# Last scan of a four-layer kernel: the next tile's decay factors made ahead of a gelu, in SBUF, and the skip products ahead of a block's first weighing

## The chip, the cores and the metric

The kernel runs on one core of a Trainium2 chip. The metric is the device time of one execution in microseconds (us). The kernel before has a median of 882.67 us over three runs (880.59 to 884.23).

## The reference, cut to what matters

The program is four layers of `x = x + s * silu(g)`, each with a mixer `s` and a feed-forward `g`. The change lies in the last layer: `s` is a selective scan (Mamba), `g` a mixture of 8 experts of which each token takes two.

```python
# x: (8, 256, 128), flattened to 2048 tokens; D_INNER 256, D_STATE 16
u, z = split(x @ W_in); uc = silu(causal_conv(u))
dt_r, B, C = split(uc @ W_x); dt = softplus(dt_r @ W_dt + b_dt); A = -exp(A_log)
dA = exp(dt[..., None] * A)                    # decay factors
h = dA * h + (dt * uc)[..., None] * B          # scan over time, 16 states a channel
y = (h * C).sum(states) + uc * D               # weighing, sum, skip
s = (y * silu(z)) @ W_out
# experts: each expert e has 256 slots
hid = gelu(expert_inputs[e] @ w1[e]);  out[e] = hid @ w2[e]
```

## The kernel before, in words

In the last layer the scan is cut into 64 tiles of 128 channels x 1024 tokens (`TILES3`: two halves of the tokens, two blocks of channels, 16 states). Sixteen tiles of one half and one channel block are a block here. Each engine has its own program in written order, and semaphores tie them together. For tile i:

- SP loads the row of B for this state, spread over 128 partitions, into one of four buffers (`b_row`, L2135).
- GpSimd (POOL) multiplies it by `dt * uc` into one of four buffers `dbu` (L2099, `dbu(i)` below). Between the products it also issues scatters of tokens (L2058, tiles 0 to 13), small steps on the rows of B and C (L2070 to L2078, tiles 20 to 29) and, from tile 28 on, four scatters of an expert's output after every fourth product (L2089).
- ScalarE (ACT) makes the decay factors: one Exp from SBUF into the PSUM pair `dA_ps` (L1906). There is one such buffer, so the Exp of tile i waits until scan i-1 has read it.
- VectorE (DVE) runs the scan (L2020): `hst = dA * state + dbu`, one input in PSUM and one in SBUF. It then weighs the tile before (`weigh(i - 1)`, L2027: times the row of C, which lies in PSUM).
- TensorE (PE) spreads the next row of C into PSUM (`c_row`, L1654), adds the weighed tile into `y` in PSUM by an identity product (L1763), and does a piece of the experts. At a block's first tile it first opens `y` with the skip product `uc * D` (`skip`, L1660).

DVE's order is scan(i), weigh(i-1), scan(i+1), weigh(i). Behind the scan of a new block's second tile it has one more product, `gate_y` (L2033), of the block before.

The experts ride on the same tiles. At tiles 22, 26, ... 50 ("gelu tiles") ScalarE, right after its Exp, loads the gelu table, runs the gelu of an expert (L1880 to L1883) and loads the exp table again. The Exp of the next tile stands behind that. At the end (from tile 56) TensorE combines the experts' outputs, which SP fetches back after all scatters (L2170).

The order of waits at the two places of the change, ahead of it:

```python
for i, (hf, n, cb) in enumerate(TILES3):          # ACT
    if i: act.wait_ge(M["scan"], i)               # scan i-1 is done
    act.activation(dA_ps, ..., ACT.Exp, ...)
    experts(i)                                    # table, gelu, table
for i, (hf, n, cb) in enumerate(TILES3):          # PE
    pe.wait_ge(M["hc"], i + 1)                    # tile i is weighed
    c_row(*TILES3[i + 1][0:2])
    if n == 0: skip(hf, cb)
```

Of the kernel before, what the change touches and what calls it, by code (L numbers as in the profile page):

```python
# [12 lines left out]
ALU = mybir.AluOpType  # L13
ACT = mybir.ActivationFunctionType
# [34 lines left out]
STATE = 16  # L49
E3, CAP, HB3 = 8, TOK // 8, 4  # L50
# [4 lines left out]
HALF = TOK // 2  # L55
# [32 lines left out]
def build(nc, x_in, pack0, packc, pack1, pack1f, pack2, far_keys, spread, onehot, wint, pack3, ew1, ew2, out):  # L88
    C0, N0 = columns(PACK0)
    with ExitStack() as ctx:  # L90
# [49 lines left out]
        def take(n):  # L140
            nonlocal o
            o += n
            return arena[:, o - n:o]
# [62 lines left out]
        def chunk(t, c):  # L206
            return t[:, c * CH:(c + 1) * CH]
# [313 lines left out]
        def pair(n):  # L521

            return ps[:, 2 * n:2 * n + 2, :].rearrange("p b n -> p (b n)")
# [962 lines left out]
        def blocks3(t):  # L1486
            return t.rearrange("p (c n) -> p c n", c=NB)
        uc, sz, dt3, du = (blocks3(take(NB * TOK)) for _ in range(4))
# [17 lines left out]
        hst = [take(HALF) for _ in range(2)]  # L1506
        dbu = [take(HALF) for _ in range(4)]
        b_sb = [gate[:, i * HALF:(i + 1) * HALF] for i in range(2)] + [take(HALF) for _ in range(2)]
        dA_ps = pair(2)
        hc = [band_f[:, i * HALF:(i + 1) * HALF] for i in range(2)]  # L1510
        b_dram = nc.dram_tensor("b_dram", (STATE, TOK), F32, kind="Internal").ap()


        TILES3 = [(hf, n, cb) for hf in range(2) for cb in range(NB) for n in range(STATE)]
        NTL = len(TILES3)

        XE_SLOT, UP_SLOT, UP_STEP, MIX_SLOT = 14, 18, 4, 56
        EARLY = 18
        OUT_SLOT = 52
        SCATTERS = [(t, k) for t in range(NT) for k in range(2)]  # L1520
# [47 lines left out]
        def l3_pe(pe):  # L1568
            M = S3
# [16 lines left out]
            def project_x(bank, c):  # L1586
                pe.wait_ge(M["uc"], 2 * c + 2)
                for k in range(NB):
                    mm = pe.matmul(ps[0:64, bank, :], W3("W_x")[:, k * 64:(k + 1) * 64], uc[:, k, c * CH:(c + 1) * CH],
                                   start=(k == 0), stop=(k == NB - 1))  # L1590
                mm.then_inc(M["x_ps"], 1)
# [59 lines left out]
            def c_row(hf, n):  # L1651
                for j in range(2):
                    t0 = hf * HALF + j * CH
                    mm = pe.matmul(ps[:, 6 + j, :], sel3[:, STATE + n, :], bc_parts[:, t0:t0 + CH], start=True, stop=True)  # L1654
                mm.then_inc(M["c_ps"], 1)

            def skip(hf, cb):
                for j in range(2):
                    t0 = hf * HALF + j * CH
                    pe.matmul(ps[:, j, :], dD[:, cb, :], uc[:, cb, t0:t0 + CH], start=True, stop=True)  # L1660
# [52 lines left out]
            def experts(i):  # L1713
                if OUT_SLOT <= i < OUT_SLOT + 2:
                    if i == OUT_SLOT:
                        pe.wait_ge(M["eo_sb"], E3)
                        pe.wait_ge(M["yz"], NB)
                    project_out(3 - (i - OUT_SLOT), i - OUT_SLOT)
                if XE_SLOT <= i < XE_SLOT + NCH:
                    to_features(i - XE_SLOT)  # L1720
                e, at = (i - UP_SLOT) // UP_STEP, (i - UP_SLOT) % UP_STEP
                if i >= UP_SLOT and e < E3:
                    if at < 2:
                        up(e, at)
                    elif at == 3:
                        down(e, 0)
                        down(e, 1)
                if MIX_SLOT <= i < MIX_SLOT + NT // 2:
                    combine(2 * (i - MIX_SLOT))
                    combine(2 * (i - MIX_SLOT) + 1)  # L1730

            def late_dt(i):
                if i == 1:
                    pe.wait_ge(M["dtr"], NCH)
                    project_dt(2, 2, 0)
                    project_dt(3, 2, 1)
                elif i in (5, 6):
                    pe.wait_ge(M["plus"], i)
                    project_dt(i - 3, 3, i - 5)
                elif i == XE_SLOT:  # L1740
                    pe.wait_ge(M["plus"], 2 * NCH)
# [8 lines left out]
            pe.wait_ge(M["conv"], 8)  # L1750
            project_x(3, 3)
            for i, (hf, n, cb) in enumerate(TILES3):
                pe.wait_ge(M["hc"], i + 1)
                if i + 1 == NTL // 2:
                    pe.wait_ge(M["bc_pool"], 2)
                if i + 1 < NTL:
                    c_row(*TILES3[i + 1][0:2])
                if n == 0:
                    if i:
                        pe.wait_ge(M["yz"], i // STATE)  # L1760
                    skip(hf, cb)
                for j in range(2):
                    mm = pe.matmul(ps[:, j, :], ident, hc[i % 2][:, j * CH:(j + 1) * CH],  # L1763
                                   start=False, stop=True, skip_group_check=True)
                mm.then_inc(M["y"], 1)
                late_dt(i)
                experts(i)
# [7 lines left out]
        def l3_act(act):  # L1775
            M = S3
# [13 lines left out]
            def silu_conv(c):  # L1790
                for k in range(NB):
                    act.wait_ge(M["conv"], 2 * c + k + 1)
                    act.activation(uc[:, k, c * CH:(c + 1) * CH], dt3[:, k, c * CH:(c + 1) * CH], ACT.Silu).then_inc(M["uc"], 1)
# [63 lines left out]
            def late_sizes(i):  # L1857
                if i < 2:
                    keep_x(2 + i, 2 + i)
                elif i in (5, 6, 8, 9):  # L1860
                    c, k = (2, i - 5) if i < 7 else (3, i - 8)
                    size_dt(2 + k, 2 * c + k + 1, c, k)
                elif 10 <= i < 14:
                    log1p_exp((i - 6) // 2, ((i - 10) % 2,))
# [33 lines left out]
                if i % 2 == MIX_SLOT % 2 and 0 <= c < NCH:  # L1898
                    evict_g(c)

            for i, (hf, n, cb) in enumerate(TILES3):
                if i:
                    act.wait_ge(M["scan"], i)
                if n == 0:
                    act.wait_ge(M["dtq"], i // STATE + 1)
                act.activation(dA_ps, dt3[:, cb, hf * HALF:(hf + 1) * HALF], ACT.Exp,  # L1906
                               scale=negA[:, cb * STATE + n:cb * STATE + n + 1]).then_inc(M["dA"], 1)
                if i == 0:
                    act.preload_act_table_set("silu_and_others")
                    silu_conv(2)  # L1910
                    silu_conv(3)
                    act.preload_act_table_set("natural_log_exp_and_others")
                late_sizes(i)
                if OUT_SLOT + 4 <= i < OUT_SLOT + 6:
                    c = i - OUT_SLOT - 4
                    act.wait_ge(M["o_ps"], c + 1)
                    act.activation(chunk(o_half, c), ps[:, 3 - c, :], ACT.Copy).then_inc(ROWS3["o_sb"], 1)
                if i == NTL - 1:
                    act.preload_act_table_set("silu_and_others")
                    act.wait_ge(M["dbu"], NTL)  # L1920
                    for c in range(NCH // 2):
                        act.wait_ge(M["g_ps_out"], c + 1)
                        act.activation(chunk(gate, c), chunk(g_raw, c), ACT.Silu).then_inc(M["g_sb"], 1)
                experts(i)
            for i in range(NTL, NTL + 4):
                experts(i)
        def l3_dve(dve):
            M = S3
# [86 lines left out]
            def scan(i):  # L2015
                dve.wait_ge(M["dA"], i + 1)
                dve.wait_ge(M["dbu"], i + 1)
                if i >= 2:
                    dve.wait_ge(M["hc"], i - 1)
                dve.tensor_tensor_scan(hst[i % 2], dA_ps, dbu[i % 4], 0.0, ALU.mult, ALU.add).then_inc(M["scan"], 1)  # L2020

            def weigh(i):
                dve.wait_ge(M["scan"], i + 1)
# [26 lines left out]
        def l3_pool(pool):  # L2050
# [4 lines left out]
            def dispatch(n):  # L2055
                t, k = SCATTERS[n]
                pool.wait_ge(M["xt_sb"], t // 4 + 1)
                pool.indirect_dma_start(out=exp_in[k], out_offset=bass.IndirectOffsetOnAxis(ap=idx_s[:, k, t:t + 1], axis=0),  # L2058
                                        in_=x_nat[:, t, :], in_offset=None, bounds_check=SLOTS - 1,
                                        oob_is_err=False).then_inc(M["scat"], 16)  # L2060

            for n in range(EARLY):
                dispatch(n)
# [29 lines left out]
            for i, (hf, n, cb) in enumerate(TILES3):  # L2093
# [5 lines left out]
                pool.tensor_tensor(dbu[i % 4], du[:, cb, hf * HALF:(hf + 1) * HALF], b_sb[i % 4], ALU.mult).then_inc(M["dbu"], 1)  # L2099
                if EARLY + i < len(SCATTERS):  # L2100
                    dispatch(EARLY + i)
                if i in (13, 18):
# [318 lines left out]
```

## Time and profile before

| | before |
|---|---|
| median of three runs | 882.67 us |
| span of the profiled execution | 883.8 us |
| last scan, first scan tile to the end of the span | 621.7 to 883.8 us |
| PE / DVE / ACT / POOL busy, share of the span | 83% / 76% / 56% / 43% |
| granted TensorE clock, mean | 0.911 |

The profile is of one execution; its span is 1.1 us above the median of the runs. It runs from the first to the last instruction, and the page gives no other time for this execution. Shares of busy time are means over four layers with different limits; the change is read from the stretch after 621.7 us, where rows are shown in order of time. A tile's number is found by counting the 64 rows of L2020 from 621.67 us on: scan(22) starts at 711.08, scan(33) at 753.66, scan(63) at 865.61. In timeline rows, "x2" merges neighbours of one kind, and the brackets give the engine's idle time ahead of the row and what ended it.

### The profile page before, as it was taken

The page shows a single profiled execution, that of the slowest core. Times are in us where ns is not written, and L with a number is a line of the kernel's source. Part 1 is how long each engine was busy: PE and PEld are TensorE (multiplying, and loading weights), DVE is VectorE, ACT ScalarE, POOL GpSimd, SP SyncE. Part 2 cuts the span into 40 slices and gives each one's busy share as a digit, 9 for nine tenths or more (in the row PEclk, how much of TensorE's full clock was granted, in tenths as well). Part 3 has the DMA queues.
Part 4 walks back from the last instruction along what each step waited for, and adds up shares of the span by engine and source line. Part 5 has one row for each costly group of instructions (what it writes and reads, how often), then busy time and mean ns, then how long its engine had stood idle before and what let it go on. Part 6 is the DMA issues. An engine that isn't in the chain of part 4 may idle for free.

```text
span 883.8 us, 13365 instructions
## 1 busy us (share of the span) xinstructions
PE 730.7 (83%) x4706; PEld 365.7 (41%) x4720; DVE 674.3 (76%) x1330; ACT 498.7 (56%) x726; POOL 381.3 (43%) x378
## 2 busy tenths in 40 slices
PE   6986886888879995887999998994876788888887
PEld 2333642333336663432444443451222344444444
DVE  3988378799945663778898943488898898989996
ACT  5796353777764442562566663558353355554464
POOL 0000205466753552420100000017997998999960
PEclk9997796899998996795999998988699899999999
DMA  9500000001025114600000000204447354545451
GB/s 355 234 1 0 4 0 1 1 20 32 23 73 160 37 38 157 170 1 1 1 2 2 3 2 1 101 28 143 159 152 185 130 177 158 169 176 181 146 167 48
DMA packets 41186, 75.99 MB, mean 86 GB/s; under 512 B 8431, under 2 KB 26296, under 8 KB 40096
## 3 DMA queue, kind: packets, MB, share of 16 engines
q1 hardware_dynamic: 36800, 67.41, 23.2%
q0 software_dynamic: 4320, 7.72, 2.6%
q8 instruction: 39, 0.64, 0.3%
q14 instruction: 27, 0.22, 0.1%
HBM read 59.28 MB, written 17.01 MB: 86 GB/s over the span
## 4 chain that ended last, share of the span: by engine, by line
PE 37%; DVE 30%; ACT 15%; issue 14%; DMA 2%; SPq 1%; POOL 1%; DVEq 0%; ACTq 0%; POOLq 0%
DVE band L2027 5%; DVE arena L2020 5%; DVE ttr_out L939 4%; DVE xq L939 3%; PE ps L749 3%; DVE arena L925 3%; ACT ps L1906 2%; PE ps L1359 2%; PE ps L1342 2%; PE ps L614 2%; PE ps L295 2%; DVE arena L908 1%; PE ps L1763 1%; PE ps L727 1%; PE ps L708 1%
## 5 line engine op out<-in xcount | busy, mean ns | idle before, releaser
L2020 DVE TENSOR_TENSOR_SCAN arena<-ps,arena 128x1024 f32<-128x1024 f32 x64 | 146.6, 2291 | 21.8 <-ACT ps L1906 9.4
L816 ACT ACTIVATE arena<-ps 128x1024 f32<-128x1024 f32 x128 | 124.4, 1024 | 43.7 <-PE ps L738 27.0
L1906 ACT ACTIVATE ps<-arena,negA 128x1024 f32<-128x1024 f32 x64 | 71.5, 1118 | 101.3 <-DVE arena L2020 100.5
L1763 PE MATMUL ps<-band,w 128*128 128x512 f32 x256 | 122.7, 602 | 0.0
L925 DVE TENSOR_REDUCE arena<-ps 128x4 f32<-128x1024 f32 x64 | 76.0, 1217 | 11.5 <-PE ps L716 10.4
L2099 POOL TENSOR_TENSOR arena<-arena,gate 128x1024 f32<-128x1024 f32 x32 | 75.6, 2362 | 8.5 <-issue 5.5
L2027 DVE TENSOR_TENSOR band<-arena,ps 128x1024 f32<-128x1024 f32 x64 | 76.6, 1197 | 1.8 <-PE ps L1654 1.7
L2099 POOL TENSOR_TENSOR arena<-arena 128x1024 f32<-128x1024 f32 x32 | 75.1, 2363 | 3.7 <-DMA arena<-b_dram 2.0
L993 POOL COPY arena<-arena 128x128 f32<-128x128 f32 x32 | 8.5, 296 | 157.1 <-PE ps L749 139.3
L1654 PE MATMUL ps<-xq,sel 128*128 128x512 bf16 x115 | 36.6, 391 | 47.4 <-DVE band L2027 45.3
L749 PE MATMUL ps<-arena 128*32 128x256 f32 x1024 | 74.1, 411 | 0.8 <-ACT arena L816 0.8
L2058 POOL DMA_INDIRECT exp_in<-wf,wa x32 | 32.0, 999 | 95.3 <-DVE wa L1980 87.8
L1763 PEld LDWEIGHTS ps<-band,w 128*128 128x128 f32 x256 | 49.6, 194 | 42.8 <-issue 34.3
L727 PE MATMUL ps<-arena 32*128 32x256 f16 x512 | 51.5, 287 | 16.7 <-DVE arena L925 9.6
L716 PE MATMUL ps<-arena 32*128 32x256 f16 x512 | 52.7, 297 | 12.4 <-DVE arena L939 5.5
L1461 POOL DMA_INDIRECT e_out<-arena,band x39 | 37.9, 971 | 46.5 <-ACT arena L1410 34.7
L939 DVE CUSTOM_DVE_ANT_0 ttr_out<-ps,wf 128x256 bf16<-128x256 f32 x128 | 46.5, 420 | 7.7 <-issue 7.0
L939 DVE CUSTOM_DVE_ANT_0 xq<-ps,wf 128x256 bf16<-128x256 f32 x128 | 46.5, 420 | 6.7 <-issue 6.6
L952 POOL MEMSET arena<- 128x512 f16 x2 | 1.1, 525 | 103.7 <-DVE xT L2185 103.7
L1654 PEld LDWEIGHTS ps<-xq,sel 128*128 128x128 bf16 x128 | 8.3, 97 | 78.0 <-DVE band L2027 72.9
L749 PEld LDWEIGHTS ps<-arena 128*32 128x32 f32 x1024 | 28.1, 114 | 28.4 <-issue 15.2
L1299 POOL DMA_INDIRECT e_in<-arena,band x32 | 31.8, 994 | 10.2 <-issue 8.5
(385 smaller groups left out, 1659.9 us busy)
## 6 DMA issues: line engine op xcount, KB each, us to landing
gate<-b_dram SPq DMA_DIRECT2D x32, 512.0 KB, 3.8
arena<-b_dram SPq DMA_DIRECT2D x32, 512.0 KB, 4.3
wf<-pack1f_dram SPq DMA_DIRECT2D x1, 3076.0 KB, 14.8
wf<-bias_rows SPq DMA_DIRECT2D x1, 3072.0 KB, 15.8
exp_in<-band SPq DMA_DIRECT2D x2, 1032.0 KB, 18.8
exp_out<-band SPq DMA_DIRECT2D x2, 1024.0 KB, 20.7
e_in<-band SPq DMA_DIRECT2D x2, 1024.0 KB, 25.4
arena<-e_out SPq DMA_DIRECT2D x4, 512.0 KB, 5.8
```

The source lines that it names most:

```text
L716: mm = pe.matmul(out_[:, a:a + SEQ], q_st[h, g, (b + 1) * SEQ + qb * P:(b + 1) * SEQ + (qb + 1) * P], k_st[h, g, (b + 1) * SEQ:(b + 2) * S ...
L727: mm = pe.matmul(out_[:, a:a + SEQ], k_st[h, g, b * SEQ + kb * P:b * SEQ + (kb + 1) * P], q_b[par][h, g, :], start=(l == 1 or kb == 0), st ...
L749: mm = pe.matmul(ps[32 * h:32 * h + 32, 6, (i // 2) * SEQ:(i // 2 + 1) * SEQ], v_b[pp][:, kb, i * HH + h, :], probs[i % 2][:, h, kb, :], s ...
L816: act.activation(probs[g % 2][:, 2 * pr:2 * pr + 2, :, :].rearrange("p h k n -> p (h k n)"), PAIRS[l][("S2", i, b)], ACT.Exp).then_inc(A[" ...
L925: dve.tensor_reduce(row_max[1 - par][:, :, g, 2 * pr:2 * pr + 2].rearrange("p b h -> p h b"), PAIRS[l][("S1", i, b)].rearrange("p (h b n) ...
L939: ins = dve.tensor_tensor_reduce(ttr_outs[unit % 2][:, n, :], PAIRS[l][("S1", i, b)][:, n * SEQ:(n + 1) * SEQ], bias_q[:, g * HH + h, WIN ...
L1654: mm = pe.matmul(ps[:, 6 + j, :], sel3[:, STATE + n, :], bc_parts[:, t0:t0 + CH], start=True, stop=True)
L1763: mm = pe.matmul(ps[:, j, :], ident, hc[i % 2][:, j * CH:(j + 1) * CH], start=False, stop=True, skip_group_check=True)
L1906: act.activation(dA_ps, dt3[:, cb, hf * HALF:(hf + 1) * HALF], ACT.Exp, scale=negA[:, cb * STATE + n:cb * STATE + n + 1]).then_inc(M["dA"], 1)
L2020: dve.tensor_tensor_scan(hst[i % 2], dA_ps, dbu[i % 4], 0.0, ALU.mult, ALU.add).then_inc(M["scan"], 1)
L2027: dve.tensor_tensor(hc[i % 2], hst[i % 2], pair(3), ALU.mult).then_inc(M["hc"], 1)
L2099: pool.tensor_tensor(dbu[i % 4], du[:, cb, hf * HALF:(hf + 1) * HALF], b_sb[i % 4], ALU.mult).then_inc(M["dbu"], 1)
```

## The change

ScalarE gets a second buffer, `dA_sb`, for the decay factors. It is a quarter of `uc` in SBUF (the first half of the tokens of channel block 0), whose last reader is the skip product of tile 0; hence a wait for `y` once. At a gelu tile i, ScalarE makes the factors of tile i+1 into `dA_sb` right after those of tile i, ahead of the table load and the gelu, and scan i+1 reads them there. All other tiles keep `dA_ps`; a tile behind one that uses `dA_sb` waits for the scan two tiles back. Eight tiles use SBUF: 23, 27, ... 51. On TensorE the wait for `yz` and the two skip products of a block's first tile come ahead of the wait for the weighed tile and of the row of C.

```diff
+        dA_sb = uc[:, 0, 0:HALF]
+        GELU_TILES = [UP_SLOT + UP_STEP * (e + 1) for e in range(E3)]
+        def factors(i):
+            return dA_sb if i - 1 in GELU_TILES else dA_ps
 # TensorE
             for i, (hf, n, cb) in enumerate(TILES3):
+                if n == 0:
+                    if i:
+                        pe.wait_ge(M["yz"], i // STATE)
+                    skip(hf, cb)
                 pe.wait_ge(M["hc"], i + 1)
...
-                if n == 0:
-                    if i:
-                        pe.wait_ge(M["yz"], i // STATE)
-                    skip(hf, cb)
 # ScalarE
-            for i, (hf, n, cb) in enumerate(TILES3):
-                if i:
-                    act.wait_ge(M["scan"], i)
+            def decay(i):
+                hf, n, cb = TILES3[i]
+                last_user = max((m for m in range(i) if factors(m) is factors(i)), default=-1)
+                if last_user >= 0:
+                    act.wait_ge(M["scan"], last_user + 1)
...
-                act.activation(dA_ps, dt3[...], ACT.Exp,
+                act.activation(factors(i), dt3[...], ACT.Exp,
+            for i in range(NTL):
+                if i - 1 not in GELU_TILES:
+                    decay(i)
+                if i in GELU_TILES:
+                    if i == GELU_TILES[0]:
+                        act.wait_ge(M["y"], 1)
+                    decay(i + 1)
 # VectorE
-                dve.tensor_tensor_scan(hst[i % 2], dA_ps, dbu[i % 4], 0.0, ALU.mult, ALU.add).then_inc(M["scan"], 1)
+                dve.tensor_tensor_scan(hst[i % 2], factors(i), dbu[i % 4], 0.0, ALU.mult, ALU.add).then_inc(M["scan"], 1)
```

ScalarE's order at the first gelu tile (tile 22), before; `ps` is `dA_ps`, `wint` the gelu's output, `eo` an expert's output:

```order
430 L1906 ACTIVATE ps<-arena,negA 128x1024 x3
431 L1880 ACT_TABLE_LOAD
432 L1882 ACTIVATE wint<-ps 128x1024
433 L1883 ACT_TABLE_LOAD
434 L1906 ACTIVATE ps<-arena,negA 128x1024 x2
435 L1888 ACTIVATE eo<-ps 128x256
```

And now; `arena` as output is `dA_sb`:

```order
430 L1914 ACTIVATE ps<-arena,negA 128x1024 x3
431 L1914 ACTIVATE arena<-arena,negA 128x1024
432 L1886 ACT_TABLE_LOAD
433 L1888 ACTIVATE wint<-ps 128x1024
434 L1889 ACT_TABLE_LOAD
435 L1914 ACTIVATE ps<-arena,negA 128x1024
436 L1894 ACTIVATE eo<-ps 128x256
```

One of the two Exps behind the second table load has moved ahead of the first one, and goes to SBUF.

TensorE's order at tile 0, before (L1589 is the last projection, L1654 a row of C, L1660 the skip, L1763 the sum into `y`):

```order
1667 L1589 MATMUL ps<-arena,w 64x512 x4
1668 L1654 MATMUL ps<-xq,sel 128x512 x2
1669 L1660 MATMUL ps<-arena,dD 128x512 x2
1670 L1763 MATMUL ps<-band,w 128x512 x2
1671 L1654 MATMUL ps<-xq,sel 128x512 x2
```

And now (L1666 is the skip, L1660 the row of C):

```order
1667 L1595 MATMUL ps<-arena,w 64x512 x4
1668 L1666 MATMUL ps<-arena,dD 128x512 x2
1669 L1660 MATMUL ps<-xq,sel 128x512 x2
1670 L1769 MATMUL ps<-band,w 128x512 x2
1671 L1660 MATMUL ps<-xq,sel 128x512 x2
```

The skip and the row of C have changed places; the same holds at tiles 16, 32 and 48.

## Rows read from the trace of the kernel before

**Rows 1.** The page's costliest groups: the scan and GpSimd's product

```profile
L2020 DVE TENSOR_TENSOR_SCAN arena<-ps,arena 128x1024 f32<-128x1024 f32 x64 | 146.6, 2291 | 21.8 <-ACT ps L1906 9.4
L2099 POOL TENSOR_TENSOR arena<-arena 128x1024 f32<-128x1024 f32 x32 | 75.1, 2363 | 3.7 <-DMA arena<-b_dram 2.0
```

**Rows 2.** Waits from 620 to 884 us: engine and line waited for, total, times, longest

```profile
DVE arena L2020 <- ACT ps L1906: 9.4, 8, 1.4
```

**Rows 3.** Timeline of ScalarE at gelu tile 22: start, duration, instruction

```profile
709.88 1.12 ACT L1906 ACTIVATE ps<-arena,negA 128x1024 f32<-128x1024 f32 x1 [2.42 <-DVE arena L2020]
711.01 1.28 ACT L1880 ACT_TABLE_LOAD   x1
...
714.65 1.12 ACT L1906 ACTIVATE ps<-arena,negA 128x1024 f32<-128x1024 f32 x1
```

**Rows 4.** Timeline of VectorE: scans 21, 22, 23, 29, 33, and a weighing

```profile
707.55 2.29 DVE L2020 TENSOR_TENSOR_SCAN arena<-ps,arena 128x1024 f32<-128x1024 f32 x1
...
711.08 2.29 DVE L2020 TENSOR_TENSOR_SCAN arena<-ps,arena 128x1024 f32<-128x1024 f32 x1
713.29 1.20 DVE L2027 TENSOR_TENSOR band<-arena,ps 128x1024 f32<-128x1024 f32 x1
715.80 2.29 DVE L2020 TENSOR_TENSOR_SCAN arena<-ps,arena 128x1024 f32<-128x1024 f32 x1 [1.31 <-ACT ps L1906]
...
738.17 2.29 DVE L2020 TENSOR_TENSOR_SCAN arena<-ps,arena 128x1024 f32<-128x1024 f32 x1
...
753.66 2.29 DVE L2020 TENSOR_TENSOR_SCAN arena<-ps,arena 128x1024 f32<-128x1024 f32 x1 [0.30 <-POOL arena L2099]
```

**Rows 5.** Timeline of GpSimd: products 24, 29, 33, 36, 37, a small step, scatters

```profile
713.33 2.35 POOL L2099 TENSOR_TENSOR arena<-arena,gate 128x1024 f32<-128x1024 f32 x1
715.76 1.15 POOL L2078 TENSOR_TENSOR xq<-ttr_out,spread 32x512 bf16<-32x512 f32 x1
...
735.57 2.35 POOL L2099 TENSOR_TENSOR arena<-arena,gate 128x1024 f32<-128x1024 f32 x1
...
751.17 2.40 POOL L2099 TENSOR_TENSOR arena<-arena,gate 128x1024 f32<-128x1024 f32 x1
...
758.11 2.38 POOL L2099 TENSOR_TENSOR arena<-arena,gate 128x1024 f32<-128x1024 f32 x1
760.65 1.01 POOL L2089 DMA_INDIRECT exp_out<-eo,wa  x1 [0.16 <-issue]
...
765.50 2.37 POOL L2099 TENSOR_TENSOR arena<-arena,gate 128x1024 f32<-128x1024 f32 x1
```

**Rows 6.** Timeline of VectorE: two steps on 32 columns, both from two SBUF inputs

```profile
590.71 0.19 DVE L1979 TENSOR_TENSOR wa<-wa 128x32 f32<-128x32 f32 x1
...
698.10 2.30 DVE L2044 SCALAR_TENSOR_TENSOR wa<-wa 128x32 uint32<-128x32 f32 x1
```

**Rows 7.** Timeline of GpSimd: a scatter at 612 us, and around the second step

```profile
612.71 1.12 POOL L2058 DMA_INDIRECT exp_in<-wf,wa  x1 [0.30 <-issue]
...
697.98 2.38 POOL L2099 TENSOR_TENSOR arena<-arena,gate 128x1024 f32<-128x1024 f32 x1
700.29 2.37 POOL L2110 TENSOR_TENSOR arena<-arena 128x1024 f32<-128x1024 f32 x1
```

**Rows 8.** Groups of VectorE by shape: the first layer's scan from SBUF alone

```profile
L447 DVE TENSOR_TENSOR_SCAN arena<-arena 96x1024 f32<-96x1024 f32 x4 | 9.1, 2286 | 0.1
```

**Rows 9.** Timeline of TensorE: the skip products of tile 0

```profile
629.64 3.62 PE L1660 MATMUL ps<-arena,dD 128*128 128x512 f32 x4
```

**Rows 10.** Timeline of VectorE: weighing 2 and scan 16

```profile
636.15 1.22 DVE L2027 TENSOR_TENSOR band<-arena,ps 128x1024 f32<-128x1024 f32 x1 [1.44 <-PE ps L1654]
...
683.98 2.29 DVE L2020 TENSOR_TENSOR_SCAN arena<-ps,arena 128x1024 f32<-128x1024 f32 x1 [3.87 <-POOL arena L2099]
```

**Rows 11.** Timeline of SP's queue: the second fetch of the experts' outputs

```profile
842.55 0.51 SPq L2170 DMA_DIRECT2D s_sb<-exp_out  x1
```

**Rows 12.** Time to landing of these fetches

```profile
DMA to landing us min/median/max: 4.6/5.4/6.1
```

More of the change, by code:

```diff
@@ L1899, in experts @@
                     evict_g(c)
-            for i, (hf, n, cb) in enumerate(TILES3):
-                if i:
-                    act.wait_ge(M["scan"], i)
+            def decay(i):
[3 more added lines that the diff above has]
+                    act.wait_ge(M["scan"], last_user + 1)
                 if n == 0:
                     act.wait_ge(M["dtq"], i // STATE + 1)
-                act.activation(dA_ps, dt3[:, cb, hf * HALF:(hf + 1) * HALF], ACT.Exp,
+                act.activation(factors(i), dt3[:, cb, hf * HALF:(hf + 1) * HALF], ACT.Exp,
                                scale=negA[:, cb * STATE + n:cb * STATE + n + 1]).then_inc(M["dA"], 1)
+            for i in range(NTL):
[5 more added lines that the diff above has]
+                    decay(i + 1)
                 if i == 0:
```

## Prediction

> **What bounds the kernel now.** I read the costliest groups first. From 621.7 us on the scan is the largest group of VectorE (64 times 2.29 us), and GpSimd's product, which feeds it, is as long, 2.36 us [rows 1]. Next came the waits of that stretch: ScalarE holds up the scan 8 times for 9.4 us in all [rows 2]. Then the timelines of the engines side by side, to see which of these waits the end still feels.
>
> VectorE's pitch is 3.53 us a tile when nothing holds it (scan 21 to scan 22). From scan 22 to scan 23 it is 4.72: the row shows 1.31 us idle until ScalarE, 1.19 more than the pitch [rows 4]. ScalarE's rows say why: Exp of tile 22 at 709.88, then two table loads and the gelu, and the Exp of tile 23 only at 714.65, though scan 22, which frees the PSUM buffer, ended at 713.37 [rows 3, 4]. Of the 8 waits one is scan 1 (1.4, the longest). Six are this stall of 1.31 (scans 23, 27, 31, 39, 43, 47), and one at scan 35 is the rest, 9.4 - 1.4 - 6 x 1.31 = about 0.15, of which 0.05 is beyond the pitch: there `gate_y` (scan 33 is the second tile of a block) gives ScalarE 1.2 us more. At scan 51, behind the next `gate_y`, there is none.
>
> GpSimd is the second bound. From the product of tile 29 to that of 33 and on to 37 it goes 735.57, 751.17, 765.50 us; the last step, 14.33 us, is four products of 2.31 (751.17 to 758.11 holds three) and four scatters of 4.85 in all, with no row that waits for another engine [rows 5]. VectorE, freed of its stall, needs 4 x 3.53 = 14.12, and 14.4 as a mean with `gate_y` every sixteenth tile. Scan 33 already waits for GpSimd: its product ends at 753.57, the scan starts at 753.66 [rows 4, 5].
>
> **The change part by part.**
>
> *The stall goes.* With the factors of tile 23 made at 711.0 to 712.1, ScalarE's gelu and loads end 1.1 us later, still ahead of the Exp of tile 24, due at about 717. One Exp more in a row costs nothing there: between gelu tiles ScalarE idles 2.4 us a tile [rows 3]. Six stalls of 1.19 and 0.05 are 7.2 us. But three of the six (23, 27, 31) lie ahead of scan 33, which waits for GpSimd anyway. As GpSimd runs without a pause from scan 16's product on, a VectorE that is earlier only waits longer: those 3.6 us are lost. Kept are 39, 43, 47 and the 0.05: **-3.6 us**. For this the products must still be ready. At scan 37 (768.9) the product, begun at 765.50, is 1.0 us early [rows 5], and VectorE gains 14.33 - 14.12 = 0.2 on it per four tiles: 0.4 us are left at scan 49, and then `gate_y` adds 1.2.
>
> *The scan's second input moves from PSUM to SBUF.* In itself it costs nothing: the first layer's scan with all operands in SBUF takes 2.29 us too [rows 8]. But then GpSimd was idle. What happens beside a product of GpSimd, two small steps of VectorE show, each on 32 columns and with both inputs in SBUF. The one with GpSimd idle takes 0.19 us [rows 6]. The other, at 698.10, takes 2.30 and ends at 700.40, just behind the product of GpSimd that ran from 697.98 to 700.36 [rows 6, 7]. A weighing, with one input in PSUM, runs beside a product at 1.20 us [rows 4, 5]. So a VectorE instruction with two SBUF inputs waits until GpSimd's product has ended, and gets in before the next. Whether GpSimd waits in turn while such a scan runs, no row of before shows. Below, it waits for nothing (0); above, for the whole scan (2.29), if the first comer holds the other to its end, as the product did. I take 2.29, the mirror of the only row there is. A scatter beside VectorE steps with two SBUF inputs took 1.12 instead of about 1.0 [rows 7], so I let scatters pass.
>
> The Trainium skill, "SBUF — State Buffer", section "Who interferes with whom", says that a VectorE instruction with two SBUF inputs contends with a GpSimd instruction that reads SBUF, and that whichever starts first holds the other off to its end. The 2.30 us of the small step agrees for one direction [rows 6]; for the other no row here shows it. By the page the sum is the one with 2.29 per meeting.
>
> Where do the eight scans meet products?
> - Scan 23 is due at 711.08 + 3.53 = 714.6. Product 24 runs 713.33 to 715.68: the scan starts at 715.7, ends at 718.0 (before: 718.1), and the small step that GpSimd began at 715.76 starts then: GpSimd +2.2 [rows 4, 5]. The stall saved is spent on this wait.
> - Scan 27 is due at 715.7 + 4 x 3.53 = 729.8. Product 28 then runs to about 731.4 (4 products and small steps after 24, 2.2 late), the scan goes 731.4 to 733.7, and the next small step waits: GpSimd +4.4.
> - Product 29 thus ends at 735.57 + 2.35 + 4.4 = 742.3, and scan 29, before at 738.17, starts at 742.4. Scan 31 (749.6) waits one us for product 32, and behind that come scatters, so GpSimd loses nothing more. Scan 33: 753.66 + 4.4 = 758.1: **+4.4 us**.
> - From here the phases fall well. After product 33, 34, 35 and 36 take until 6.95 us behind it, then scatters run for 4.85. Scan 35 comes 2 x 3.53 + 1.15 = 8.2 us after scan 33, inside the scatters, and each later one (39, 43, 47, 51) is 14.1 us on, against GpSimd's 14.3. The scans meet no product, and the -3.6 us come in full.
>
> *The skip ahead.* At tile 0 its 3.62 us stand behind the first weighing [rows 9]; they move into TensorE's idle time before. Weighing 2, which sits idle 1.44 us for TensorE, comes earlier. But scan 16 idles 3.87 for GpSimd's product, and that for the fetch of a row of B that SP issues behind the scatters of tokens: nothing on this path waits for VectorE [rows 10]. So it is 0. At 16, 32 and 48 the skip goes beside a weighing (1.20 us). It takes between half of tile 0's time and all of it, 1.8 to 3.6 us, so the next row of C comes 0.6 to 2.4 us later. It is needed only behind the next scan, 2.3 us on. I take 0, near the lower end; at the upper one it would be up to 0.5 at each of the three.
>
> *The end.* The fetches of the experts' outputs follow GpSimd, so they land 4.4 us later, while VectorE is 0.8 late. The second is issued at 842.55 and takes 4.6 to 6.1 [rows 11, 12], so 851.6 to 853.1. TensorE wants it at about 850.8 (behind the sum of tile 56) and needs 3.1 us of each 3.53: it waits up to 2.3 us and the next row of C is just in time. I take 0, at most 1 us.
>
> Sum against the span: 883.8 + 4.4 - 3.6 = 884.6. The span is 1.1 above the median, so on the median **883.5 us**.
>
> **The rivals.**
> 1. *GpSimd is not held by the scan* (0 instead of 2.29). For it: no row shows it held. Against: a hold in one direction to an instruction's end. Scan 33 stays at 753.66, and 3.6 us remain: 882.67 - 3.6 = 879.1.
> 2. *GpSimd does not bind, and the two-input wait is absent.* All 7.2 us come: 875.5. Against it stand scan 33's row and the 2.30 us [rows 4, 6].
> 3. *Slower: the scatters are held as well.* The place is the scatters behind products 32, 36, ... into which scans 35 to 51 fall. If issuing one needs what the scan holds, each of these five scans costs GpSimd 2.29: 16.6 us per four tiles, more than the 15.3 of VectorE before. From scan 33 on GpSimd then sets the pitch and ends 4.4 + 5 x 2.29 = 15.9 us late at product 53, of which about 5.2 was lead (its product is begun at 822.7 by the period of 14.3, the scan at 830.3): +10.7, 893.4. It decides once the hold exceeds 0.1 us per scan (14.4 against 14.3) and the 1 us of lead at scan 37 is used up. Against: 1.12 us for a scatter beside such steps [rows 7].
>
> **How the numbers follow.** A measurement of this kernel tells 0.5% (4.4 us) from no change. My forecast has 0.66, its own range 881.5 to 886 (one more meeting ahead of scan 33 is +2.3, noise 1.5). Rival 1 has 0.18, rival 2 0.05, rival 3 0.11. Faster by over 0.5% (under 878.3): all of rival 2, a third of rival 1, little else: 0.12. Slower (over 887.1): rival 3 and the upper end of mine: 0.15. Within: 0.73. The range 878.5 to 887.5 leaves out rival 2, most of rival 3 and the edge of rival 1.
>
> **What would show it.** Right: scans 23 and 27 with rows of about 3.4 and 3.9 us (wait included), products or small steps of GpSimd of over 3 us beside them, scan 33 waiting for GpSimd 4 us later than before, scans 35 to 51 at 2.29 with no idle for ScalarE. Wrong: GpSimd's rows unchanged beside scan 23 (rival 1), or scatters beyond 2 us in place of 1.0 (rival 3). The forecast falls if a later scan than 31 meets a product, or if scan 33 does not wait for GpSimd.

## The result: slower by 1.15%, and the profile after

| | before | after |
|---|---|---|
| median of four runs each | 883.45 us | 894.28 us (891.57 to 897.65) |
| ratio to before, 95% interval | 1 | 1.0115 (1.0086 to 1.0145) |
| span of the profiled execution | 883.8 us | 891.5 us |
| scan 0 to the end of the span | 262.1 us | 271.7 us |
| granted TensorE clock, mean | 0.911 | 0.912 |

The forecast was 883.5 us with a range to 887.5; the third rival stood at 893.4. The profiled execution after took 893.36 us, 1.9 more than its span, and scan 0 starts 1.9 us earlier in it than in that of before, in layers that the diff doesn't touch. So offsets are counted from scan 0 here, each kernel's from its own, and "+5.9" means that much later than in the kernel before. Of the 10.8 us between the medians, the profiled pair shows 9.6 behind scan 0. In the changed kernel the scan is L2036, GpSimd's product L2115, the experts' scatter L2105, the small steps L2086 to L2094, a weighing L2043, the combine L1709.

The groups first, which answer to [rows 1]: scans with one input in PSUM, scans from SBUF alone, and the experts' scatter (981 ns as a mean before).

```profile
L2036 DVE TENSOR_TENSOR_SCAN arena<-ps,arena 128x1024 f32<-128x1024 f32 x56 | 128.3, 2290 | 26.2 <-POOL arena L2115 19.2 <-ACT ps L1914 1.7
L2036 DVE TENSOR_TENSOR_SCAN arena<-arena 128x1024 f32<-128x1024 f32 x8 | 21.5, 2689 | 1.1
L2105 POOL DMA_INDIRECT exp_out<-eo,wa x32 | 38.9, 1216 | 9.2 <-issue 7.5 <-POOL xq L2092 0.8 <-DVE arena L2036 0.8
```

The eight SBUF scans are 0.4 us longer as a mean, and the scatters took 7.5 us more in all. The scatter's group before, and the waits for GpSimd's product from 630 us on before:

```profile
L2089 POOL DMA_INDIRECT exp_out<-eo,wa x32 | 31.4, 981 | 9.2 <-issue 7.5 <-POOL xq L2076 0.8 <-DVE arena L2020 0.8
```

```profile
DVE arena L2020 <- POOL arena L2099: 5.5, 3, 3.9
```

The waits of the same stretch after, which answer to [rows 2]:

```profile
DVE arena L2036 <- POOL arena L2115: 19.2, 11, 6.0
PE ps L1709 <- DMA s_sb<-exp_out: 3.3, 1, 3.3
```

ScalarE no longer holds up the gelu tiles' scans; GpSimd holds scans up 11 times for 19.2 us (before 3 times for 5.5; the longest, at scan 16, is 6.0 instead of 3.9), and TensorE waits once for the experts' outputs. ScalarE's rows at tile 22 show the edit working as meant, against [rows 3]: `dA_sb` is made at 709.25, and the Exp of tile 24 is done at 715.15, ahead of its scan at 717.56.

```profile
709.25 1.13 ACT L1914 ACTIVATE arena<-arena,negA 128x1024 f32<-128x1024 f32 x1
...
714.03 1.12 ACT L1914 ACTIVATE ps<-arena,negA 128x1024 f32<-128x1024 f32 x1
```

VectorE's timeline, against [rows 4]: scans 23, 27, 29, 31, 33, 35, 41 and 53, then weighing 59.

```profile
712.93 3.38 DVE L2036 TENSOR_TENSOR_SCAN arena<-arena 128x1024 f32<-128x1024 f32 x1
...
728.16 3.52 DVE L2036 TENSOR_TENSOR_SCAN arena<-arena 128x1024 f32<-128x1024 f32 x1
...
740.22 2.29 DVE L2036 TENSOR_TENSOR_SCAN arena<-ps,arena 128x1024 f32<-128x1024 f32 x1 [3.90 <-POOL arena L2115]
...
747.41 3.15 DVE L2036 TENSOR_TENSOR_SCAN arena<-arena 128x1024 f32<-128x1024 f32 x1
...
757.66 2.29 DVE L2036 TENSOR_TENSOR_SCAN arena<-ps,arena 128x1024 f32<-128x1024 f32 x1 [2.45 <-POOL arena L2115]
...
766.05 2.29 DVE L2036 TENSOR_TENSOR_SCAN arena<-arena 128x1024 f32<-128x1024 f32 x1
...
788.30 2.29 DVE L2036 TENSOR_TENSOR_SCAN arena<-ps,arena 128x1024 f32<-128x1024 f32 x1 [1.17 <-POOL arena L2115]
...
834.95 2.29 DVE L2036 TENSOR_TENSOR_SCAN arena<-ps,arena 128x1024 f32<-128x1024 f32 x1 [1.16 <-POOL arena L2115]
...
861.31 1.22 DVE L2043 TENSOR_TENSOR band<-arena,ps 128x1024 f32<-128x1024 f32 x1 [2.72 <-PE ps L1660]
```

Scans 23, 27 and 31 begin while a product runs and carry its rest in their row. Scan 33 stands at +5.9. Scans 35 to 51 take 2.29, so they wait for nothing, and yet scans 41, 45, 49 and 53 wait 1.16 or 1.17 each for GpSimd. GpSimd's timeline, against [rows 5], tells why: products and steps at scans 23 and 27, the scatter at scan 31, then those around scan 35, and the products of tiles 37, 41 and 53 with the scatter at scan 51.

```profile
711.82 2.35 POOL L2115 TENSOR_TENSOR arena<-arena,gate 128x1024 f32<-128x1024 f32 x1
714.24 3.02 POOL L2094 TENSOR_TENSOR xq<-ttr_out,spread 32x512 bf16<-32x512 f32 x1
...
727.18 2.35 POOL L2115 TENSOR_TENSOR arena<-arena,gate 128x1024 f32<-128x1024 f32 x1
729.60 2.48 POOL L2092 COPY xq<-spread 32x512 bf16<-32x512 bf16 x1
...
748.57 2.81 POOL L2105 DMA_INDIRECT exp_out<-eo,wa  x1
...
765.95 0.97 POOL L2105 DMA_INDIRECT exp_out<-eo,wa  x1 [0.30 <-issue]
767.22 1.91 POOL L2105 DMA_INDIRECT exp_out<-eo,wa  x1 [0.30 <-issue]
769.43 0.97 POOL L2105 DMA_INDIRECT exp_out<-eo,wa  x1 [0.30 <-issue]
770.42 2.37 POOL L2115 TENSOR_TENSOR arena<-arena,gate 128x1024 f32<-128x1024 f32 x1
...
785.84 2.38 POOL L2115 TENSOR_TENSOR arena<-arena,gate 128x1024 f32<-128x1024 f32 x1
...
826.96 2.96 POOL L2105 DMA_INDIRECT exp_out<-eo,wa  x1 [0.31 <-issue]
...
832.48 2.38 POOL L2115 TENSOR_TENSOR arena<-arena,gate 128x1024 f32<-128x1024 f32 x1
```

Two things are to be seen. First, the hold works both ways. Product 24 runs to 714.17; scan 23, begun at 712.93, ends 2.29 us after 714.02; and the step begun at 714.24 takes 3.02 instead of 1.15. At scan 27 a copy takes 2.48 instead of 0.60. Second, **scatters are held too**, one in each of the six SBUF scans from 31 to 51: 2.81, 1.91, 2.08, 1.84, 1.84 and 2.96 us instead of 0.97. Scan 35 ends at 766.05 + 2.29 = 768.34 and the held scatter at 769.13; all six end 0.78 to 0.82 us after their scan. From product 37 to product 41 GpSimd needs 15.42 us instead of the 14.33 of [rows 5].

Added up on GpSimd: 1.87 and 1.88 at scans 23 and 27, 1.84 at scan 31 (5.6 together), then 0.94, 1.11, 0.87, 0.87 and 1.99 at scans 35 to 51 (5.8). With the 0.4 that scan 16 is late this gives 11.8. Product 53 begins 832.48 - 619.76 = 212.7 us behind scan 0, before it did 822.71 - 621.67 = 201.0: 11.7 late. Its lead of 5.2 us before the scan is used up, and scan 53 is at +6.6.

The rest is lost at the end. These are rows of TensorE (combine products, then the row of C), the second fetch on SP's queue, against [rows 11], and two stretches of all engines (start:end, length, busy us and count of PE, PEld, DVE, ACT and POOL, then the granted clock, DMA share and GB/s):

```profile
858.29 0.79 PE L1709 MATMUL ps<-dg,wf 128*128 128x128 f32 x2 [3.28 <-DMA s_sb<-exp_out]
858.88 0.63 PE L1709 MATMUL ps<-dg,s_sb 128*128 128x128 f32 x2
...
860.16 1.06 PE L1660 MATMUL ps<-xq,sel 128*128 128x512 bf16 x2
```

```profile
852.59 0.51 SPq L2186 DMA_DIRECT2D s_sb<-exp_out  x1
```

```profile
855.00:858.20 3.20, 0.01 (x1) 0.00 (x0) 3.07 (x3) 1.12 (x1) 3.20 (x2) 0.95 1.07 303
858.20:861.00 2.80, 2.71 (x10) 2.29 (x11) 0.39 (x1) 1.29 (x4) 2.44 (x2) 0.50 1.18 290
```

In SP's queue the fetches stand behind a row of B, whose buffer comes free with a product of GpSimd. So they were issued with GpSimd's delay (from scan 0, 852.59 is 11.95 later than 842.55) and not with VectorE's (6.7). TensorE idled 3.28 us, and then ran at a granted clock of 0.50, the lower of its two levels (1.2 GHz): the row of C took 1.06 us instead of about 0.6. Weighing 59 waited 2.72, and scan 60 is at +9.6.

### The profile page after: what moved, and what is told of

Same layout as the page of the kernel before. It is cut to its first block, busy times and chain, and to the rows that moved or that the text cites. A ratio compares the mean times of both kernels' runs of the same rounds, so it can differ in the third digit from the quotient of the medians.

```text
span 891.5 us, 13365 instructions
## 1 busy us (share of the span) xinstructions
PE 732.4 (82%) x4706; PEld 365.3 (41%) x4720; DVE 677.4 (76%) x1330; ACT 498.9 (56%) x726; POOL 392.5 (44%) x378
## 4 chain that ended last, share of the span: by engine, by line
PE 33%; DVE 21%; issue 17%; POOL 16%; ACT 9%; DMA 3%; SPq 1%; POOLq 0%; DVEq 0%; ACTq 0%
POOL arena L2115 7%; DVE ttr_out L939 4%; DVE xq L939 3%; PE ps L749 3%; POOL exp_in L2074 3%; POOL exp_out L2105 3%; DVE arena L925 3%; PE ps L1342 2%; PE ps L1359 2%; PE ps L614 2%; PE ps L295 2%; DVE arena L2036 2%; DVE arena L908 1%; PE ps L727 1%; PE ps L708 1%
## 5 line engine op out<-in xcount | busy, mean ns | idle before, releaser
L2036 DVE TENSOR_TENSOR_SCAN arena<-ps,arena 128x1024 f32<-128x1024 f32 x56 | 128.3, 2290 | 26.2 <-POOL arena L2115 19.2
L1769 PE MATMUL ps<-band,w 128*128 128x512 f32 x256 | 124.6, 610 | 0.0
L1914 ACT ACTIVATE ps<-arena,negA 128x1024 f32<-128x1024 f32 x56 | 62.5, 1117 | 86.9 <-DVE arena L2036 86.1
L2115 POOL TENSOR_TENSOR arena<-arena,gate 128x1024 f32<-128x1024 f32 x32 | 75.5, 2360 | 8.3 <-issue 5.8
L2043 DVE TENSOR_TENSOR band<-arena,ps 128x1024 f32<-128x1024 f32 x64 | 76.6, 1197 | 2.9 <-PE ps L1660 2.7
L2115 POOL TENSOR_TENSOR arena<-arena 128x1024 f32<-128x1024 f32 x32 | 75.1, 2363 | 4.7 <-DMA arena<-b_dram 4.2
L1660 PE MATMUL ps<-xq,sel 128*128 128x512 bf16 x115 | 37.6, 401 | 43.3 <-DVE band L2043 40.5
L2105 POOL DMA_INDIRECT exp_out<-eo,wa x32 | 38.9, 1216 | 9.2 <-issue 7.5
L1660 PEld LDWEIGHTS ps<-xq,sel 128*128 128x128 bf16 x128 | 9.3, 100 | 74.2 <-DVE band L2043 67.0
```

The costliest lines, as they stand in the source:

```text
L1914: act.activation(factors(i), dt3[:, cb, hf * HALF:(hf + 1) * HALF], ACT.Exp, scale=negA[:, cb * STATE + n:cb * STATE + n + 1]).then_inc(M[ ...
L2036: dve.tensor_tensor_scan(hst[i % 2], factors(i), dbu[i % 4], 0.0, ALU.mult, ALU.add).then_inc(M["scan"], 1)
L2043: dve.tensor_tensor(hc[i % 2], hst[i % 2], pair(3), ALU.mult).then_inc(M["hc"], 1)
L2105: pool.indirect_dma_start(out=exp_out[k], out_offset=bass.IndirectOffsetOnAxis(ap=idx_g[:, k, 2 * e + t:2 * e + t + 1], axis=0), in_=eo[e ...
```

## The experiments

Each ran beside the kernel before on the same chip; the ratio has its 95% interval. The offsets of scans, counted from scan 0 of each profile against that of before, come from one execution each, and the ratio from all of them, so the two can differ by some microseconds: the changed kernel with the fetch earlier is at +7.6 by scan 63, and its ratio stands for 5.3 us.

| run | scan 16 | scan 33 | scan 53 | scan 63 | ratio |
|---|---|---|---|---|---|
| after | +0.4 | +5.9 | +6.6 | +9.7 | 1.0115 (1.0086 to 1.0145) |
| skip alone | +0.8 | +0.8 | +0.8 | +0.8 | 0.9996 (0.9974 to 1.0018) |
| SBUF alone | +0.2 | +5.8 | +7.3 | +12.0 | 1.0109 (1.0073 to 1.0145) |
| one SBUF input | +0.7 | +0.8 | -2.8 | -0.8 | 0.9986 (0.9962 to 1.0010) |
| SBUF, old order | -0.1 | +5.6 | +5.8 | +9.1 | 1.0118 (1.0078 to 1.0157) |
| first three tiles | +0.6 | +6.2 | +6.7 | +6.7 | 1.0046 (1.0025 to 1.0067) |
| last five tiles | +0.6 | +0.6 | +2.1 | +5.9 | 1.0062 (1.0037 to 1.0087) |
| after, fetch earlier | +0.7 | +6.3 | +7.4 | +7.6 | 1.0060 (1.0040 to 1.0080) |
| one SBUF input, fetch earlier | +0.3 | +0.3 | -3.3 | -3.3 | 0.9956 (0.9939 to 0.9972) |
| before, fetch earlier | +0.3 | +0.4 | +0.4 | +0.4 | 1.0003 (0.9982 to 1.0025) |
| skip, rows of B first | -5.4 | +0.4 | +0.5 | +0.5 | 0.9977 (0.9950 to 1.0005) |

**The two parts apart.** The kernel before with the skip moved, and the changed kernel with the skip put back:

```diff
+                if n == 0:
+                    if i:
+                        pe.wait_ge(M["yz"], i // STATE)
+                    skip(hf, cb)
                 pe.wait_ge(M["hc"], i + 1)
```

> The kernel before with only the skip products moved ahead. Theory (the loss comes from scans with two SBUF inputs that hold GpSimd's products and scatters): nothing changes at the end, ratio 1.000 within 0.004; weighing 2 no longer waits for TensorE (1.44 us before), and scan 16 waits for GpSimd by about as much more. Rival (TensorE's new order costs something at the blocks' starts): 2 us or more slower, with weighings 17, 33 or 49 waiting for the row of C.

> The changed kernel without the move of the skip products: the eight early Exps into SBUF alone. Theory (two SBUF inputs hold GpSimd): the whole loss is here, ratio 1.009 to 1.014, scatters of up to 3 us as in the changed kernel. Rival (the skip's order is to blame): ratio 1.00 or below.

The skip alone changes nothing (0.9996). Weighing 2's wait is gone and scan 5 comes 1.9 us earlier, but scan 16 waits that much longer; against the 3.87 of [rows 10] its row now reads:

```profile
684.90 2.29 DVE L2020 TENSOR_TENSOR_SCAN arena<-ps,arena 128x1024 f32<-128x1024 f32 x1 [6.37 <-POOL arena L2099]
```

The SBUF factors alone are as slow as both together (1.0109): within the noise the whole loss is theirs.

**One SBUF input.** All as in the changed kernel, ScalarE's new order included, but the eight scans take their second input from PSUM.

```diff
-  ... hst[i % 2], factors(i), dbu[i % 4], 0.0, ...
+  ... hst[i % 2], factors(i), dA_ps if i - 1 in GELU_TILES else dbu[i % 4], 0.0, ...
```

> The changed kernel, but the eight scans read the factors from SBUF and, in place of GpSimd's product, the PSUM buffer of the factors of the tile before: one SBUF input each. It leaves the product out of the recurrence of these eight tiles; every order, every Exp and every wait on GpSimd's product stays, and the Exp behind waits one scan longer, as elsewhere. Theory (two SBUF inputs hold GpSimd): all eight scans 2.29 us, GpSimd's steps and scatters back to 1.15 and 0.97, stalls at 39, 43 and 47 gone: 3.6 us faster than before, ratio 0.996, about 880. Rival (Exps that write SBUF, or ScalarE's order, cost it): as slow as the changed kernel, ratio 1.009 or more.

VectorE's scan 23, then GpSimd's step behind product 24 and a scatter inside scan 35 (760.61 to 762.90), and TensorE's first combine:

```profile
713.18 2.29 DVE L2038 TENSOR_TENSOR_SCAN arena<-arena,ps 128x1024 f32<-128x1024 f32 x1
```

```profile
714.48 1.15 POOL L2096 TENSOR_TENSOR xq<-ttr_out,spread 32x512 bf16<-32x512 f32 x1
...
761.98 0.98 POOL L2107 DMA_INDIRECT exp_out<-eo,wa  x1 [0.30 <-issue]
```

```profile
847.60 0.79 PE L1709 MATMUL ps<-dg,wf 128*128 128x128 f32 x2 [2.25 <-DMA s_sb<-exp_out]
```

Scan, step and scatter are all back at their plain durations, and from scan 33 to scan 53 the 3.6 us come in full. So two SBUF inputs in one VectorE instruction are the cause, not SBUF as a place, ScalarE's order, or VectorE being early. But then the end gives 2.0 us back, and the total stays within the noise of before (expected was 0.996). This kernel leaves a product out of eight tiles: it serves to measure and is no improvement of the program.

**The order of ScalarE.** Factors in SBUF, but made at the old place behind the gelu:

```diff
-                if i - 1 not in GELU_TILES:
-                    decay(i)
-                if i in GELU_TILES: ... decay(i + 1)
+                decay(i)      # still into factors(i), behind scan i - 1
```

> The changed kernel with ScalarE's order of before: the Exp of tiles 23, 27, ... goes to SBUF, but only behind the gelu. Theory (two SBUF inputs hold GpSimd): the stalls for ScalarE stay and GpSimd is held as well, so it is no better than the changed kernel: 4 to 5.5 us lost by scan 33, nothing gained after, the fetch of the experts' outputs late as in the changed kernel: 889 to 895, ratio 1.007 to 1.014. Rival (the early Exp upsets the order of the engines): like before, ratio 1.000.

It is as slow (1.0118), with ScalarE's stall of 1.3 us still there. VectorE's scan 23, and what GpSimd does beside it and beside scan 27: product 25, begun while scan 23 ran, and a scatter.

```profile
715.94 2.64 DVE L2032 TENSOR_TENSOR_SCAN arena<-arena 128x1024 f32<-128x1024 f32 x1 [1.29 <-ACT arena L1913]
```

```profile
716.51 4.22 POOL L2111 TENSOR_TENSOR arena<-arena,gate 128x1024 f32<-128x1024 f32 x1
...
732.05 2.72 POOL L2101 DMA_INDIRECT exp_out<-eo,wa  x1 [0.79 <-POOL xq L2088]
```

Here even a product is held (4.22 instead of 2.36). Up to scan 33 the loss is the same +5.6, with other instructions held. Behind it VectorE's pitch with the stall (15.3 us per four tiles) is as long as GpSimd's with the holds, and nothing more is lost until the end.

**Which tiles.** SBUF factors for tiles 23, 27, 31 alone, and for 35 to 51 alone:

```diff
-        GELU_TILES = [UP_SLOT + UP_STEP * (e + 1) for e in range(E3)]
+        GELU_TILES = [UP_SLOT + UP_STEP * (e + 1) for e in range(E3)][:3]    # the other run: [3:]
```

> The changed kernel with the early Exp in SBUF at the first three gelu tiles alone (scans 23, 27, 31). Theory (GpSimd is held once by each): scan 33 is 5 to 6 us later than before, counted from scan 0; behind it nothing holds GpSimd, ScalarE's stalls at 39, 43 and 47 stay as before, the offset stays: 888 to 890, ratio 1.005 to 1.007, scatters from tile 36 on 0.97. Rival (the loss lies in the scatters behind tile 33): ratio 1.000 to 1.002.

> The changed kernel with the early Exp in SBUF at the last five gelu tiles alone (scans 35, 39, 43, 47, 51). Theory: scan 33 as before; one scatter in each group 1.8 to 3 us instead of 0.97, GpSimd's period 15.2 to 15.4 instead of 14.3, so scans 41, 45, 49 and 53 wait for it about 1 us and scan 53 is 0 to 1 us later than before instead of 3.6 earlier; the late fetch then costs 2 to 3 us: 886 to 889, ratio 1.003 to 1.005. Rival (scatters pass, as in the prediction): 3.6 us gained by scan 53, ratio 0.997 or less.

The first three alone come to 1.0046 and show the +6 at scan 33, and nothing is added behind scan 35. The last five alone come to 1.0062, more than expected. They meet no product at all. VectorE's scan 53 and GpSimd's scatter beside scan 35 in that run:

```profile
830.22 2.29 DVE L2036 TENSOR_TENSOR_SCAN arena<-ps,arena 128x1024 f32<-128x1024 f32 x1 [1.17 <-POOL arena L2115]
```

```profile
760.38 2.96 POOL L2105 DMA_INDIRECT exp_out<-eo,wa  x1 [0.30 <-issue]
```

With one SBUF input scan 53 stood at -2.8, here at +2.1: held scatters alone turn a gain of 3.6 into a loss of 1.5. The end adds 3.7 more.

**The end.** The experts' outputs are fetched one tile earlier in SP's queue: in the changed kernel, in the one with one SBUF input, and in the kernel before as a control.

```diff
-                if m == MIX_SLOT + 7:
+                if m == MIX_SLOT + 6:
```

> The changed kernel with the fetch of the experts' outputs issued one row of B earlier on SP (ahead of row 62 instead of row 63). Theory (GpSimd, held by the scans, hands over the last scatters and rows late, and TensorE then waits 3.3 us for the fetch at tile 56): the fetch starts about 2 us earlier, the wait of TensorE shrinks to about 1 us and weighing 59's wait of 2.7 us mostly goes: 2 us faster than the changed kernel, ratio to before 1.008 to 1.010. Rival (the wait there is not the fetch's time of issue): unchanged, 1.011.

> The kernel with one SBUF input in the eight scans (they read the PSUM factors in place of the product, which leaves the product out of the recurrence of eight tiles), and the experts' outputs fetched one tile earlier. Theory (the change's loss is the contention of two SBUF inputs with GpSimd's products and scatters, plus a fetch of the experts' outputs that comes too late for a VectorE that is ahead of GpSimd): scan 53 at -2.8 us against before as without the earlier fetch, no wait of TensorE for the outputs, scan 63 still at about -2.8, ratio 0.996 to 0.998. Rival (the end has a second bound, the experts' work of TensorE or GpSimd's own last scatters): scan 63 at -0.8 as without the earlier fetch, the wait only changes its name, ratio 0.9986.

> The kernel before with only the fetch of the experts' outputs one tile earlier, the control of the run with one SBUF input. Theory: before, the outputs are no later than TensorE wants them, so nothing changes: ratio 0.999 to 1.001, scan 63 within 0.3 us. Rival (before already loses time to the fetch, so that the earlier fetch gains by itself): scan 63 about 2 us earlier, ratio 0.998.

The changed kernel wins back 2.1 us at scan 63, as expected; its ratio, 1.0060, is lower than the 1.008 to 1.010 expected. The kernel before wins nothing (1.0003): there the fetch is in time. And with one SBUF input, in the kernel that leaves the product out, the whole 3.6 us now reach the end (0.9956): scans 53 and 63 of that run are both at -3.3.

```profile
825.88 2.29 DVE L2038 TENSOR_TENSOR_SCAN arena<-ps,arena 128x1024 f32<-128x1024 f32 x1
...
861.21 2.29 DVE L2038 TENSOR_TENSOR_SCAN arena<-ps,arena 128x1024 f32<-128x1024 f32 x1
```

**Scan 16.** To see whether the skip's 1.9 us could be kept, the skip was moved and SP issued two rows of B ahead of the experts' inputs:

```diff
-                if m == XE_SLOT + 2:
+                if m == XE_SLOT + 4:
                     sp_.wait_ge(M["scat"], 16 * 2 * NT)
```

> Not a part of the change: the kernel before with the skip products moved, and on SP rows 16 and 17 of B ahead of the wait for the scatters of tokens and the fetch of the experts' inputs. Theory (GpSimd sets the pace from scan 16 on and starts late because row 16 stands behind that fetch): product 16 starts at about 676 instead of 681.6, GpSimd's chain and scan 33 are 2 to 3 us earlier, and the end with them: ratio 0.997. Rival (the start of GpSimd's chain is not what sets scan 33): ratio 1.000.

GpSimd's product 16 and its next work; then VectorE's scan 17:

```profile
676.45 2.35 POOL L2099 TENSOR_TENSOR arena<-arena,gate 128x1024 f32<-128x1024 f32 x1
681.88 2.50 POOL L2120 TENSOR_TENSOR wf<-wf,s_sb 128x512 f32<-128x512 f32 x2 [3.07 <-DMA wa<-exp_in]
```

```profile
686.77 2.29 DVE L2020 TENSOR_TENSOR_SCAN arena<-ps,arena 128x1024 f32<-128x1024 f32 x1 [4.47 <-POOL arena L2099]
```

Scan 16 is 5.4 us earlier, but GpSimd then waits for the experts' inputs, scan 17 waits for GpSimd, and by scan 19 the gain is down to 0.1. Scan 33 is at +0.4, as the rival had it, and the ratio, 0.9977, can't be told from no change.

## Why the prediction was wrong

**The step that failed** is the last sentence on the second input: "A scatter beside VectorE steps with two SBUF inputs took 1.12 instead of about 1.0 [rows 7], so I let scatters pass." So the sum had no term for the scatters. In the changed kernel they were held for 0.87 to 1.99 us each, six times, 7.6 us in all. The row of 1.12 had the hold in it. This is the VectorE step beside it:

```profile
611.75 1.23 DVE L2000 TENSOR_TENSOR arena<-arena 128x1024 f32<-128x1024 f32 x1 [2.04 <-ACT arena L1849]
```

It ended at 612.98, 0.27 us after the scatter had begun, and the scatter ended 0.85 us behind it (613.83), much as the held ones end 0.78 to 0.82 behind their scans. The same pair of instructions stands in all twelve traces. There the step has 0.26 to 0.34 us left when the scatter begins, the scatter takes 1.11 to 1.19, and the difference is 0.84 or 0.85 in each. The hold was short because the step was nearly over, not because scatters pass. I read a duration without its phase against the instruction beside it.

Point by point:
- *The stall goes*: right. No wait for ScalarE at scans 23 to 51, and 3.6 us between scans 33 and 53 where only the contention was taken out. There scan 33 is as far behind scan 16 as before, so the stalls ahead of it were worth nothing, as forecast.
- *A scan with two SBUF inputs waits for the product, and holds GpSimd in turn*: right. Steps held by 1.87 and 1.88 (taken: 2.2 each), rows of scans 23 and 27 of 3.38 and 3.52 (expected 3.4 and 3.9).
- *+4.4 at scan 33*: from scan 16 on it was +5.5. The two steps give 3.75, and the scatter beside scan 31, which I counted as free, 1.84.
- *-3.6 between scans 33 and 53*: +0.7. GpSimd's period became 15.2 to 15.4 us instead of 14.3, and 16.3 at scan 51. (The 14.33 before was read rightly, but four products of 2.31 and the 4.85 make only 14.10: from product 36 to the first scatter it is 2.54, not 2.31.)
- *The skip is worth 0*: right, also in its reason.
- *The end is worth 0, at most 1*: 2.8 to 3.1 us in the changed kernel. My picture of the fetch (3.6 us later against VectorE) came about in the run with one SBUF input, and TensorE's wait there, 2.25 us, is the "up to 2.3" I had worked out. But I had the next row of C just in time at full clock. Behind that wait the granted clock was 0.50: from the first combine to the end of the row of C it was 2.93 us, and 2.0 us were lost. With the earlier fetch in the changed kernel TensorE waited 1.28 us and ran at 1.00 behind it; the same stretch took 1.58, and nothing was lost.
- *The third rival* was the case that came, by its place and its mechanism, with two sizes off: 0.9 to 2.0 us a scatter instead of 2.29, and an end that it did not price. At scan 53 it had +10.7, measured +6.6; the end, for which it had nothing, added 3.1. That the total came so near its 893.4 is luck. Its chance of 0.11 rested on the row misread above.
- *The first rival* (879.1) would not have come out in full either: without any hold the kernel measured 0.9986, as the end takes 2 of the 3.6 us back.

The Trainium skill, "SBUF — State Buffer", section "Who interferes with whom", says that a DMA stalled by a VectorE operation is one whose descriptors GpSimd makes, and infers that `tensor_tensor` (a scan is not named there), which takes only the read side that the two engines share, does not stall that work. The trace differs: beside a `tensor_tensor` it was the 1.12 of [rows 7], and the scatter's issue went from 0.97 to as much as 2.96 us beside a scan with both inputs in SBUF, and back to 0.98 with one of them in PSUM. For these scatters the measurement decides. What the scatter needs during the scan (its indices lie in SBUF) was not tried apart, so why it is held stays open.

Open is also where the last 1.2 us of the medians' difference of 10.8 lie; single runs of one kernel differ by more than that.

## What to carry to other kernels

Before a VectorE operand moves from PSUM to SBUF, list everything GpSimd does beside that instruction, DMA issues included: two SBUF inputs cost both engines here, and the one that pays in the end may be a queue that follows GpSimd. When a row is to show that two things don't disturb each other, look at how long they overlapped, not only at its duration. And a stall that goes is worth only what the next bound leaves: here 7.2 us of stalls were 3.6 behind GpSimd's bound, 1.5 behind the fetch, and 3.6 again only once the fetch was moved as well.

## What the hardware showed that was not expected

- A scatter that began 0.10 us before the scan (765.95 against 766.05) passed in 0.97; the next one, begun inside the scan, ended 0.79 after it. The scatter of 2.96 at scan 51 began 0.11 behind the start of its scan (826.96 against 826.85). So it needs what the scan holds early in its issue.
- With two products of GpSimd back to back, a waiting VectorE instruction still gets in between them: the small step of 32 columns on VectorE took 2.30 before [rows 6], one product's length and not two, though the next product followed at once [rows 7].
- A TensorE wait of 2.25 or 3.28 us was followed by a stretch at a granted clock of 0.50, one of 1.28 by 1.00. The short wait cost the end nothing, the longer ones most of their length.
